# Key and value weights in quarters, layer norm by pairs of token tiles, and the position part of tile 0 ahead of its keys

## The diff under test

The weights come in four quarters of 256 columns, each contiguous in memory, into `hid` (unused until later) in place of `rot`; ACT makes all high parts, VectorE all rests (one quarter of both weights before the first tile, one in each of tiles 0, 1 and 2), and GpSimd has no part in it. The loads of `w_up` and `w_down` wait until the stage in `hid` is free. The layer norm's statistics and scaling go by pairs of token tiles, all on VectorE. Values are projected ahead of keys. In tile 0 the position part runs through to its turn before the key products. The gates move from the turns into the products.

```diff
@@ loads
-            load_half(key_stage, w_key, 0, key_in)
-
-            for i in range(TT):
+            load_quarter(value_stage, w_value, 0, value_in)
+            load_quarter(key_stage, w_key, 0, key_in)
+
+            for i in range(GATHERS_FIRST):
                 sp.wait_ge(gathered[i], 16)
-            load_half(value_stage, w_value, 0, value_in)
-            load_half(value_stage, w_value, 1, value_in)
-            load_half(key_stage, w_key, 1, key_in)
+            for q in range(1, QUARTERS):
+                load_quarter(value_stage, w_value, q, value_in)
+                load_quarter(key_stage, w_key, q, key_in)
+            sp.dma_start(out_w[:, :, :].rearrange("p c d -> p (c d)"), w_out).then_inc(out_w_in, 16)
             sp.dma_start(roots[:, :], shape_consts[:, TT * D:]).then_inc(roots_in, 16)
-            sp.dma_start(smalls[:, :], small).then_inc(small_in, 16)
+
+            sp.wait_ge(key_split, QUARTERS)
             sp.dma_start(up_stage, w_up).then_inc(up_in, 16)
+            sp.wait_ge(value_split, QUARTERS)
             sp.dma_start(down_stage, w_down).then_inc(down_in, 16)
-            sp.dma_start(out_w[:, :, :].rearrange("p c d -> p (c d)"), w_out).then_inc(out_w_in, 16)
@@ GpSimd
-            scale_rest(value_scaled, value_stage, value_in, scales[:, 0, :])
-            pool.wait_ge(added, TT)
-            scale_rest(key_scaled, key_stage, key_in, scales[:, 1, :])
-            split_rest(0, value_w, value_scaled, value_hi[1], 1)
-            split_rest(1, key_w, key_scaled, key_hi, 2)
@@ ACT
+            rotor_trig(1)
+
+            def take_high(w, stage, scale, landed, q, done):
+                act.wait_ge(landed[q], 16)
+                act.activation(w[:, 0, q, :, :], stage[:, q, :, :], ACT.Copy, scale=scale).then_inc(done, 1)
+
+            def take_highs(q):
+                take_high(value_w, value_stage, UNIT, value_in, q, value_hi)
+                take_high(key_w, key_stage, KEY_SCALE, key_in, q, key_hi)
+
+            take_highs(0)
+            for pair in range(TT // 2):
+                act.wait_ge(xt_ready, pair + 1)
+                act.activation(x_half(0, pair), xt_half(pair), ACT.Copy).then_inc(x_hi, 1)
+            take_highs(1)
             round_key(0)
...
+                if j + 2 < QUARTERS:
+                    take_highs(j + 2)
@@ TensorE
-            for k in range(DT):
-                turn_half(xt_ps, k).then_inc(xt_ready, 1)
-            keep_warm(WARM_AFTER, uv_ps[0])
-            pe.wait_ge(key_hi, 1)
+            for i in range(TT):
+                tr = turn_tile(i)
+                if i % 2 == 1:
+                    tr.then_inc(xt_ready, 1)
+                keep_warm(WARM_AFTER, uv_ps[0])
+            project_value(0)
             project_key(0)
-            pe.wait_ge(value_hi[0], 1)
-            project_value(0)
             drop_key_turns(0)
             turns(2)
+            project_value(1)
             project_key(1)
-            project_value(1)
             drop_key_turns(1)
@@ VectorE
+            def split_quarter(w, stage, scale, high, q, done):
+
+                dve.wait_ge(high, q + 1)
+                dve.scalar_tensor_tensor(w[:, 1, q, :, :], stage[:, q, :, :], scale, w[:, 0, q, :, :], ALU.mult,
                                          ALU.subtract).then_inc(done, 1)
 
+            def split_quarters(q):
+                split_quarter(value_w, value_stage, UNIT, value_hi, q, value_split)
+                split_quarter(key_w, key_stage, KEY_SCALE, key_hi, q, key_split)
...
+            add_encoding(0)
+            add_encoding(1)
+            stats1(0)
+            stats1(1)
+            norm_pair(0)
+            add_encoding(2)
+            stats1(2)
+            add_encoding(3)
+            stats1(3)
+            norm_pair(1)
+            normalise_pair(0)
+            split_quarter(value_w, value_stage, UNIT, value_hi, 0, value_split)
+            normalise_pair(1)
+            split_quarter(key_w, key_stage, KEY_SCALE, key_hi, 0, key_split)
+            x_low(0)
+            x_low(1)
...
-                dve.tensor_tensor(q[:, 0:2, :], v, rotor[:, j, :, :], ALU.mult).then_inc(prod_ready, 1)
+                dve.scalar_tensor_tensor(prod[j % 2][:, 0:2, :], v_twice(j), gate[:, j, 0:1], rotor[:, j, :, :], ALU.mult,
+                                         ALU.mult).then_inc(prod_ready, 1)
...
-                dve.scalar_tensor_tensor(rot[j % 2][:, 0:2, :], mem[j % 2][:, 0:2, 1:T + 1], gate[:, j, 0:1],
-                                         rotor[:, j, :, :], ALU.mult, ALU.mult).then_inc(turned, 1)
+                dve.tensor_tensor(rot[j % 2][:, 0:2, :], mem[j % 2][:, 0:2, 1:T + 1], rotor[:, j, :, :], ALU.mult
+                                  ).then_inc(turned, 1)
...
+            position_products(0)
+            scans(0, 0)
+            fill(0, 0)
+            turn_positions(0)
+            key_products(0)
+            scans(0, 1)
+            split_quarters(1)
+            fill(0, 1)
+            turn_keys(0)
+
+            for j in range(1, CT):
+                position_products(j)
+                key_products(j)
+                scans(j, 0)
+                scans(j, 1)
+                if j + 1 < QUARTERS:
+                    split_quarters(j + 1)
```

More of the change, by code:

```diff
@@ L166, in build, with quarters @@
         out_scale = sb("out_scale", [P, TT])
[L169 to L172, removed]
+        def quarters(first):
+            return hid[:, first:first + CT // 2, :].rearrange("p c t -> p (c t)").rearrange(
+                "p (q k c) -> p q k c", q=QUARTERS, k=DT)
+        key_stage, value_stage = quarters(0), quarters(CT // 2)
         sizes = x_norm[:, :, :].rearrange("p a d -> p (a d)")
@@ L190, in build, with xt_half, x_half @@
         xt_ps = o_ps[:, :, :].rearrange("p a d -> p (a d)")
+        def xt_half(pair):
+            return xt_ps[:, pair * T:(pair + 1) * T].rearrange("p (k t) -> p k t", k=DT)
+        def x_half(part, pair):
+            return x_parts[:, part, :, pair * T // 2:(pair + 1) * T // 2]
         total_ps = turn_ps[0][:, 0:2]
@@ L202, in build @@
             sem("idx_in"), sem("small_in"), sem("encoded"), sem("freq_in"), sem("time_in"))
-        key_in, value_in = [sem(f"key_in{i}") for i in range(2)], [sem(f"value_in{i}") for i in range(2)]
+        key_in, value_in = [sem(f"key_in{i}") for i in range(QUARTERS)], [sem(f"value_in{i}") for i in range(QUARTERS)]
         up_in, down_in, roots_in, out_w_in = sem("up_in"), sem("down_in"), sem("roots_in"), sem("out_w_in")
@@ L211, in build @@
             sem("rotor_ready"))
-        key_hi, value_hi, key_split, value_split, rest_scaled, rest_split = (
-            sem("key_hi"), [sem(f"value_hi{i}") for i in range(2)], sem("key_split"), sem("value_split"), sem("rest_scaled"),
-            sem("rest_split"))
+        key_hi, value_hi, key_split, value_split = (
+            sem("key_hi"), sem("value_hi"), sem("key_split"), sem("value_split"))
         abs_summed, abs_total, w_step, w_rounded, ternary = (
@@ L287, in _ @@
                     bounds_check=VOCAB - 1, oob_is_err=True).then_inc(gathered[i], 16)
+            pool.wait_ge(consts_set, 1)
+            for pair in range(TT // 2):
+                both = slice(2 * pair, 2 * pair + 2)
+                pool.wait_ge(norm1_ready, pair + 1)
+                pool.tensor_tensor(rstd1[:, 1, both], rstd1[:, 0, both], c_minus_half[:, both], ALU.pow
+                                   ).then_inc(rstd1_step, 1)
             def rsqrt(norm, rstd, step):
@@ L402, in _ @@
             rotor_trig(0)
[L404 to L417, removed]
-            for k in range(DT):
-                act.wait_ge(xt_ready, k + 1)
-                act.activation(x_parts[:, 0, k, :], xt_ps[:, k * T:(k + 1) * T], ACT.Copy).then_inc(x_hi, 1)
-            rotor_trig(1)
+            rotor_trig(1)
+            def take_high(w, stage, scale, landed, q, done):
[5 more added lines that the diff above has]
+            take_highs(0)
+            for pair in range(TT // 2):
+                act.wait_ge(xt_ready, pair + 1)
+                act.activation(x_half(0, pair), xt_half(pair), ACT.Copy).then_inc(x_hi, 1)
+            take_highs(1)
             round_key(0)
@@ L559, in keep_warm, with turn_tile, project @@
                     pe.matmul(bank[:, 0:P], ident[:, :], ident[:, :], start=True, stop=True)
[L561 to L568, removed]
-                return tr
-            def project(dest, weights, j, more):
+            def turn_tile(i):
+                pe.wait_ge(x_ready, i + 1)
+                for k in range(DT):
+                    at = i // 2 * T + k * T // 2 + i % 2 * P
+                    tr = pe.matmul(xt_ps[:, at:at + P], x_norm[:, i, k * P:(k + 1) * P],
+                                   ident[:, :], is_transpose=True, start=True, stop=True, skip_group_check=True)
+                return tr
+            def project(dest, weights, j, more, halves):
+                q, cols = j // 2, slice(j % 2 * P, j % 2 * P + P)
```

(84 more changed lines are left out.)

86 lines of the change are left out of this document (24 added, 62 removed).

## The computation

```python
h = emb[x] + sinusoidal_pe                                   # 512 tokens x 256, on each core
xn = layernorm(h)
k_real, v = xn @ Wk, xn @ Wv                                 # 256 -> 1024
k = exp(1j * k_real * 10);   rotors = exp(1j * t * freqs)
out_pos   = real(cumsum(v * rotors) * conj(rotors)) / sqrt(t + 1)
out_assoc = real(cumsum(v * conj(shift(k))) * k) / sqrt(t + 1)
h = h + (out_pos * gate[:, 0] + out_assoc * gate[:, 1]) @ Wo # 1024 -> 256
h = h + bit_linear(silu(conv3(bit_linear(layernorm(h), w1))), w2)
```

## Baseline

| What | Value |
|---|---|
| Device time, median of 3 runs | 138.54 us (136.68 to 138.83) |
| Profiled execution, its own time | 136.91 us |
| Span in the profile, slowest core | 134.4 us (cores 130.3 to 134.4) |
| Busy on that core | DVE 112.7 us (84%), PE 99.5 (74%), ACT 84.7 (63%), POOL 40.6 (30%) |
| Chain that ended last, by engine | DVE 48%, issue 15%, PE 14%, DMA 11%, ACT 5% |
| Products with the rotor, line 839 | 8, mean 1210 ns |
| Products with the key, line 841 | 8, mean 1207 ns |
| Turns, lines 871 and 877 | 8 each, mean 1291 and 1273 ns |
| Adding of the halves on GpSimd, line 324 | 7, mean 2364 ns |

### One profiled run, no edit

The page is one execution under the profiler, slowest core; times in us unless marked ns, Lnnn a source line. Parts: engine busy times, 40 slices in busy tenths (PEclk is TensorE's granted clock), DMA queues, the critical chain, the costliest instruction groups (busy, mean ns, idle before and its releaser), DMA issues.

```text
span 134.4 us, 1454 instructions; the slowest of 8 cores (130.3 to 134.4 us)
## 1 busy us (share of the span) xinstructions
PE 99.5 (74%) x472; PEld 62.9 (47%) x472; DVE 112.7 (84%) x187; ACT 84.7 (63%) x139; POOL 40.6 (30%) x37
## 2 busy tenths in 40 slices
PE   0145155997489969699696945969799797995991
PEld 0025141333125618266282724858589652454780
DVE  3508616999999999999999999999949559999881
ACT  3092637389977476865668969003979758894920
POOL 4570406995060150702407024072504500000000
PEclk9999999999959999999999996589999999999999
DMA  4692499992000000000000000000000000000013
GB/s 85 130 276 56 120 248 257 304 368 117 2 0 2 5 0 0 0 0 0 0 0 0 5 0 0 0 0 0 0 0 0 0 7 0 0 0 0 0 39 117
DMA packets 3158, 7.18 MB, mean 53 GB/s; under 512 B 720, under 2 KB 1488, under 8 KB 2768
## 3 DMA queue, kind: packets, MB, share of 16 engines
q1 hardware_dynamic: 2816, 6.45, 16.4%
q0 software_dynamic: 192, 0.52, 1.6%
q10 hardware_dynamic: 144, 0.13, 0.3%
HBM read 6.59 MB, written 0.52 MB: 53 GB/s over the span
## 4 chain that ended last, share of the span: by engine, by line
DVE 48%; issue 15%; PE 14%; DMA 11%; ACT 5%; POOL 3%; SPq 0%; DVEq 0%; POOLq 0%
DVE mem L851 16%; DVE prod L839 7%; DVE rot L877 7%; DMA rot<-w_value 6%; DVE mem L860 5%; PE uv_ps L581 3%; DMA h<-emb,idx 3%; PE o_ps L609 2%; DMA idx<-tokens 2%; ACT hid L507 2%; DVE prod L841 2%; POOL h L284 2%; PE turn_ps L697 2%; DVE rot L871 1%; PE o_ps L735 1%
## 5 line engine op out<-in xcount | busy, mean ns | idle before, releaser
L609 PE MATMUL o_ps<-out_w,rot 128*128 128x256 f32 x112 | 29.0, 417 | 4.6 <-POOL rot L324 4.6
L324 POOL TENSOR_TENSOR rot<-rot 128x1024 f32<-128x1024 f32 x7 | 16.5, 2364 | 41.7 <-DVE rot L877 41.7
L609 PEld LDWEIGHTS o_ps<-out_w,rot 128*128 128x128 f32 x112 | 22.9, 209 | 9.6 <-POOL rot L324 5.2
L851 DVE TENSOR_TENSOR_SCAN mem<-prod 128x256 f32<-128x256 f32 x32 | 22.0, 747 | 0.0
L581 PE MATMUL uv_ps<-x_parts,key_w 128*128 128x512 f16 x48 | 14.6, 440 | 3.0 <-ACT x_parts L420 1.9
L581 PE MATMUL uv_ps<-x_parts,value_w 128*128 128x512 f16 x48 | 12.9, 409 | 4.6 <-DVE prod L841 4.6
L581 PEld LDWEIGHTS uv_ps<-x_parts,value_w 128*128 128x128 f16 x48 | 4.6, 105 | 12.7 <-DVE prod L841 7.2
L860 DVE TENSOR_TENSOR mem<-mem,prod 128x512 f32<-128x512 f32 x16 | 10.3, 686 | 0.0
L871 DVE SCALAR_TENSOR_TENSOR rot<-mem,smalls,rotor 128x1024 f32<-128x1024 f32 x8 | 10.3, 1291 | 0.0
L353 ACT ACTIVATE rounded_rotor<-turn_ps 128x512 f32<-128x512 f32 x8 | 4.7, 593 | 8.8 <-PE turn_ps L546 8.8
L877 DVE SCALAR_TENSOR_TENSOR rot<-mem,smalls,key 128x1024 f32<-128x1024 f32 x8 | 10.2, 1273 | 0.0
(11 more groups left out here) (129 smaller groups left out, 202.7 us busy)
## 6 DMA issues: line engine op xcount, KB each, us to landing
rot<-w_key SPq DMA_DIRECT2D x2, 512.0 KB, 10.1
rot<-w_value SPq DMA_DIRECT2D x2, 512.0 KB, 7.6
hid<-w_up SPq DMA_DIRECT2D x1, 1024.0 KB, 12.2
hid<-w_down SPq DMA_DIRECT2D x1, 1024.0 KB, 14.1
out_w<-w_out SPq DMA_DIRECT2D x1, 1024.0 KB, 15.9
encoding<-shape_consts SPq DMA_DIRECT2D x1, 512.0 KB, 6.5
result<-h SPq DMA_DIRECT2D x4, 128.0 KB, 1.9
freq_in_rows<-freq_rows ACTq DMA_DIRECT2D x1, 129.0 KB, 3.2
```

Source lines behind the costliest of these rows:

```text
L324: pool.tensor_tensor(r[:, 0:2, :], r[:, 0:2, :], r[:, 2:4, :], ALU.add).then_inc(pair_ready, 1)
L609: return pe.matmul(o_ps[:, i, :], part[:, tokens_of_tile], out_w[:, j, :], start=start, stop=stop, skip_group_check=True)
L851: r = dve.tensor_tensor_scan(m[:, s, 2:T + 2:2], q[:, s, 0:T:2], q[:, s, 1:T:2], 0.0, ALU.add, ALU.add)
```

## A guess before measuring

VectorE was taken to bound the kernel from the first product on. Tile 0 ending 6.0 us earlier, less 2.4 for later quarters, gives 3.6; 3.5 off 138.5 was taken, with 134.7 us predicted, range 132.3 to 136.9.

## On the chip

New time over old: 0.9686, so faster.

The changed kernel takes 132.96 us (median of 4 runs, 132.76 to 133.73), the kernel before 137.61 us in the same series (median of 4, 136.6 to 138.83). The ratio is 0.9686, 95% interval 0.9634 to 0.9738: 3.1% faster, about 4.3 us. The time lies in the forecast range (134.7 us, 132.3 to 136.9), and faster by over 2% was the likeliest outcome.

The account below looks back on a forecast made before the run.

Parts of the forecast that it names:

- The start: Before time the forecast subtracted from: 3.5 us off 138.5, allowing that the before median may lie above an undisturbed one.
- VectorE bounds the kernel from the first product on: All tiles: VectorE sets the time tile after tile, so the end of tile 0's last turn counts, plus VectorE's later additions.
- The later loads of w_up and w_down: Weight loads issued near 47 us, claimed to land well before tile 5.
- First product near 20.5 us: Ahead of tile 0: second pair's parts ready near 17.8, first value projection, at 2.60 us, done near 20.5.
- Tile 0 over at 32.0 us: Tile 0's last turn: ends at 32.0 us where it was 38.0 before, about 6.0 earlier.
- the key projection: Tile 0: ends near 23.0, sines at 26.5, so VectorE idles 1.7 us before the key products.
- The rests of the weights' other quarters, made by VectorE in tiles 1 and 2, give back 2.4 us: Tiles 1 and 2: quarters left for them cost VectorE 2 x 1.2 = 2.4 us of the gain.
- Moving the gates from turns to products costs and gains nothing: Products and turns: gates moved between them swap like for like, no net time.
- All of the gain lies on the path: Whole kernel: the net 6.0 - 2.4 = 3.6 us is all on the path; 3.5 taken.
- The strongest way to the other side: Seven tiles: GpSimd's add slows three-operand products by 1.64, 10.8 us lost, giving 145.7 us; slower by over 2%, chance 0.06.

## Review

### Why the prediction was right, and where a step was off

**The outcome and its main cause.** The forecast was 134.7 us and faster by over 2%; measured were 132.96 us and a ratio of 0.9686 (0.9634 to 0.9738), 4.3 us. The main cause is the path from the gathered tokens to the end of the first channel tile: from the last adding of the encoding to the last turn of tile 0 it takes 24.1 us before and 17.85 us after (means of eight cores). Neither of the two parts that were tried alone does that (23.0 us with the loads early, 23.3 without GpSimd's work). Four parts shorten it together: value weights that arrive in time, GpSimd's scaling and subtracting gone, values projected ahead of keys, and the norm by pairs. Done alone in the kernel before, earlier loads gave 1.0016 (0.9927 to 1.0104), and GpSimd's work taken out gave 0.9985 (0.9931 to 1.0038). Undone alone in the changed kernel, late values gave 0.9854 and the rests on GpSimd 0.988, some 2.3 and 2.7 us lost; keys first gave 0.9747 and one norm 0.9763, which their times alone do not tell from the changed kernel, but in their traces the path is 1.50 and 1.65 us longer; these two undone together gave 0.9886 (0.9832 to 0.9939), 2.7 us lost, with a path 3.2 us longer. How the gain divides among the four has no answer that does not depend on the order in which they are undone: the losses add to more than the gain. A fifth part no run undid: with ACT making all high parts, and quarters in place of halves, VectorE works 1.4 us on weights ahead of the first product, against 4.5 in the kernel before with GpSimd's work taken out (7.6 with it). What that gives by itself is open; in that kernel VectorE stood idle 2.43 us just ahead of the first product, so there it was not what held it up.

**That the total came so near is in part luck.** On the slowest cores tile 0 ended 7.3 us earlier and not 6.0, and the other tiles brought 0.8 us that were not forecast, while 1.8 us were lost behind the last turn; the errors partly cancel. The start was off too: the forecast took its gain off 138.5 us, and the median of the kernel before was 137.6 in the comparison. Of the 1.7 us by which the forecast was too high, 0.9 are that start.

**VectorE bounds the kernel from the first product on: right.** The schedule ahead of the first product set the time, and after it VectorE was busy in the tiles, on the slowest core with no wait longer than 0.2 us, the one in tile 1 for ACT's copy of a value quarter. The page before shows the same: nine tenths in every slice from the eighth to the 29th, with no slice of eight tenths among them. The later loads of w_up and w_down, which landed 6.3 and 9.6 us after their issue, were in time.

**First product near 20.5 us: right**, at 20.40 on the slowest core and 19.6 to 20.4 on all. Two small errors cancel in it: the value projection began at 18.13 us and not 17.8, and took 2.16 and not 2.6. VectorE's wait of 3.99 us for a value half is gone.

**Tile 0 over at 32.0 us: 1.3 us too late, it ended at 30.7.** The term that was mis-sized is the key projection. It was given the 2.6 us that six matmuls took before at that point, and took 1.46, so the keys were ready at 25.1 and VectorE idled 0.13 us and not 1.7.

**The rests of the weights' other quarters, made by VectorE in tiles 1 and 2, give back 2.4 us: right**, 2.49 in the mean.

**Moving the gates from turns to products costs and gains nothing: off by 0.8 us.** Each three-operand product is longer by 0.06 us and each turn shorter by as much. But in the kernel before the first scan behind the products began 0.26 us ahead of the end of GpSimd's add and took 0.81 us, against 0.69 with GpSimd at rest. The longer products fill that wait of 0.12 us, while the shorter turns bring everything forward: a tile takes 8.20 us instead of 8.32, 0.12 less in each of seven tiles. With the gates put back alone every tile took 8.32 again.

**All of the gain lies on the path: right up to the last turn, and partly lost behind it on the core that ended last.** On the slowest core after, the turns of tile 7 end 5.3 us earlier than on the slowest before, and the second norm starts only 3.5 us earlier. Around it TensorE's timeline on that core, and its granted clock in stretches (stretch, length, busy time and instructions, granted clock, DMA share, GB/s):

```profile
85.14 6.74 PE L602 MATMUL o_ps<-out_w,rot 128*128 128x256 f32 x16 [2.44 <-POOL rot L318]
```

```profile
84.00:88.00 4.00, 2.86 (x7) 0.56 0.00 0
88.00:92.00 4.00, 4.00 (x13) 0.59 0.00 0
92.00:96.00 4.00, 4.00 (x20) 1.00 0.00 0
```

The same 16 matmuls take 3.72 us on core 2, at a granted clock of 1.00 and behind a wait of 1.12 us. On the slowest core they came behind a wait of 2.44 us for GpSimd's add, in which the clock fell. At 0.56, near the lower of the two levels (1.2 and 2.4 GHz), it held up the matmuls behind it, so that the last projection ended at 97.1 us with VectorE's sums ready at 93.2: 3.6 us from the last sums to the second norm, against 1.7 to 2.1 on the seven other cores. This is read from one execution. The kernel before had a 6.75 us projection on its slowest core one tile earlier; there TensorE waited 1.22 us for GpSimd before its next projection, so that it held up nothing.

**The strongest way to the other side did not happen.** It was that GpSimd's add slows the three-operand products by 1.64. They take 1.27 us each with the add of 2.37 us beside them, here in tile 2:

```profile
40.36 1.27 DVE L838 SCALAR_TENSOR_TENSOR prod<-uv_ps,smalls,rotor 128x1024 f32<-128x1024 f32 x1
```

```profile
40.52 2.37 POOL L318 TENSOR_TENSOR rot<-rot 128x1024 f32<-128x1024 f32 x1 [7.34 <-DVE rot L876]
```

What GpSimd holds up are instructions whose inputs all lie in SBUF: two normalisings 2.77 us for 0.73, a copy of a weight half 2.84 for 0.69, two scans 3.13 for 1.27. A product has one input in PSUM. The profile before had shown this: its products, 1.21 us each, ran under an add of 2.37 us in tiles 1 to 7, while the four scans of tile 0 took 4.19. Nor is 4.19 against 2.55 a factor of 1.64 on every scan. The scans of tile 0 one by one (count, then shortest, median and longest in ns):

```profile
L851 DVE TENSOR_TENSOR_SCAN mem<-prod x4: 658/658/2443, 30.3 to 33.8; 128x256 f32<-128x256 f32 x4
```

Only the first was long; it ended at 32.71 us, 0.55 behind the end of GpSimd's last subtraction.

The Trainium skill, page "SBUF — State Buffer", section "Who interferes with whom", says that a VectorE instruction contends with GpSimd when it has two SBUF inputs (and the GpSimd instruction reads SBUF) or runs in a two-port mode, that one with at most one SBUF input outside these modes does not, and that the later of the two waits for the whole of the earlier one. With that section the traces agree: the products were untouched, and with the rests put on GpSimd two normalisings, started at 15.50 and 16.80 us, each just behind a GpSimd instruction (15.46 and 16.69), ended 0.15 us behind the end of it, at 16.88 and 18.15.

**What the prediction did not name** is the spread of the cores. Before, the value half reached them at very different times: VectorE's wait for it was 0.23 us on one core and 3.99 on the slowest, and the metric takes the slowest. The row is that one core's:

```profile
17.19 0.69 DVE L821 TENSOR_SCALAR value_w<-rot 128x1024 f16<-128x1024 f32 x1 [0.23 <-DMA rot<-w_value]
```

After, the last turns end within 1.1 us of each other and not 4.1. In the mean of the cores the last turn is 3.64 us earlier, on the latest core 4.99.

### What to carry to other kernels

Where several chains of about equal length meet at one instruction, shorten them together, and count the gain of each only with the others in place: two parts of this change did nothing alone, and each cost over 2 us when it was missing. GpSimd's help is not free to VectorE: before giving it element work, see which VectorE instructions run beside it, and keep there those that read from PSUM. And on eight cores look at a wait on every core, since the metric is its longest.

### What the runs showed of the hardware

- With GpSimd at work on SBUF, VectorE's scans, copies and scalings took up to 4.1 times as long (2.84 us for 0.69), and GpSimd's own instructions up to 1.8 times (2.25 for 1.27 us); products with an input in PSUM kept their time (1.27 to 1.28 us).
- It is a wait and no even slowing: a scan that began while GpSimd's add ran ended 0.55 to 0.56 us behind the add's end, in all 168 tiles looked at (tiles 1 to 7 on eight cores, in the kernel before, the changed kernel and the changed kernel with the gates put back). Begun 0.26 us ahead of that end it took 0.82 us, begun 0.15 ahead 0.70.
- With 512 KB more of weights issued ahead of them in the kernel before, the gathers of 128 rows landed 4.6 to 6.7 us after their issue (medians of the eight cores), against 3.1 to 4.5 without. In the changed kernel with keys first, which does not have the 512 KB more, it was 3.4 to 6.1 us, so these runs do not give the size of the effect.
- The second projection, six matmuls of 512 columns, took 2.60 us in the kernel before and 1.46 in the changed kernel, where TensorE had gone from transposes to projections with 0.35 us between them; before, it had stood idle 1.93 and 1.08 us there. The granted clock is 1.00 in both stretches, so the rows do not say why.
